# Graph attention on one Trainium2 core: the four turns of a chunk between score matmuls instead of in a row

## The chip, the cores and the metric

The kernel runs on one core of a Trainium2 chip. The metric is the device time of one execution in microseconds (us); less is better. The core's engines work side by side and wait for each other through semaphores: TensorE (PE; its weight loads are listed apart as PEld), VectorE (DVE), ScalarE (ACT), GpSimd (POOL) and SyncE (SP), which issues most of the DMA transfers.

## The reference

4096 nodes with 256 features go through two attention layers and one graph convolution, each behind a layer norm and with a residual. All is float32. What the change touches is the attention layer:

```python
proj = x @ W                          # 4096 x 512
Wh, Ws = jnp.split(proj, 2, axis=-1)
scores = Wh @ Ws.T                    # 4096 x 4096
a = jax.nn.softmax(scores, axis=-1) * adj
out = a @ Wh
out = out + x
return jax.nn.leaky_relu(out, 0.01)
```

The adjacency matrix `adj` (4096 x 4096, of zeros and ones) masks the probabilities after the softmax. The convolution computes `relu(dinv * ((adj + I) @ (dinv * h)) @ weight)`.

## The kernel before

Float32 accuracy comes from splitting: a matrix is held as a high part, rounded to the type that TensorE multiplies in one pass (float32r), and a low part with the rest. A product takes three matmuls: high by high, high by low, low by high (`three_passes`, L220 to L225).

The stages are: layer norm; then for each of the two layers a projection (L1033 to L1069), which makes `wh` and `ws` in both parts, and the attention; last the convolution, which for this adjacency matrix runs in a bf16 form with its own turns (`turn_bf`, L1160) and multiplications (L1176).

**The attention** goes over 32 tiles of 128 rows, and in each tile over 8 chunks of 512 columns. One chunk passes through these operations:

- scores: six matmuls of 128 by 128 by 512 on TensorE, two halves of the features by three passes, summed in one of four PSUM banks (`make_scores`, L1072);
- copy: VectorE copies the bank to the buffer `S` and takes the row maximum along the way (L813);
- exponential on ScalarE, in place (L543), once the maximum over all eight chunks is known (L818);
- mask: GpSimd multiplies the chunk by the adjacency rows (L452) and counts up `masked`;
- turn: four 128 by 128 transposes on TensorE into one of two PSUM banks (`turn`, L980 to L988); the last one counts up `turned`;
- split of the turned chunk: ScalarE casts it to the high part (L488), VectorE subtracts for the low part (L763), which counts up `pt_lo_ready`;
- multiplication by `wh`: four times two matmuls, one of 512 columns (high part by both parts of `wh`, L1003) and one of 256 (low part by the high part, L1007), summed over the tile in one of two PSUM banks (`multiply`, L990).

At the end of a tile VectorE divides by the row sum and adds the residual (`finish_tile`, L829); in every second tile it also compares adjacency pieces with their bf16 copy (L860).

The order on each engine is written out by hand. On TensorE a step (L1087) of tile t and chunk c holds three things: scores that are LEAD = 3 chunks plus one tile ahead, the turns of the next chunk, the multiplication of chunk c:

```python
if more >= 1 and c < last_step_c:
    make_scores(t + 1, 1 - par, c + LEAD, t2 + par)
if more == 2 and c >= last_step_c:
    make_scores(t + 2, par, c - last_step_c, t2 + 1)
if c < CHUNKS - 1:
    pe.wait_ge(masked, n + c + 2)
    turn(par, c + 1, S)
```

`more` is 2 for the tiles 0 to 29 of a layer, 1 for tile 30 and 0 for tile 31, and `last_step_c` is 5, so that tile 30 makes scores in its first five steps and tile 31 in none. Before the steps of a layer TensorE makes the scores of tile 0 and three chunks of tile 1 and turns the first chunk (L1103 to L1117).

The waits that count here are those of TensorE for `scores_copied` (a score bank is free again, L1076), `masked` (L1096, L1099), `pt_lo_ready` (L994) and `acc_free` (L993); of VectorE for `scores_made` and `turned`; of ScalarE for `turned`; and of SP for `scores_made` ahead of the load of a later tile's `wht` (L334).

Of the kernel before, what the change touches and what calls it, by code (L numbers as in the profile page):

```python
# [20 lines left out]
def gnn_kernel(nc, x, adj, w_stack, w_conv, out):  # L21
# [8 lines left out]
    P = 128  # L30
    N, D = x.shape
    LAYERS = w_stack.shape[0]
    TILES = N // P
    DH = D // P
    CW = 512
    CHUNKS = N // CW
# [10 lines left out]
    LEAD = 3  # L47
# [3 lines left out]
    last_step_c = CHUNKS - LEAD  # L51
# [6 lines left out]
    with ctx:  # L58
        def sem(name):
            return ctx.enter_context(nc.semaphore(name))  # L60
# [8 lines left out]
        def sb(name, shape, dt, scope=ctx):  # L69
            return scope.enter_context(nc.sbuf_tensor(name, shape, dt))  # L70
# [16 lines left out]
        ident = sb("ident", [P, P], f32)  # L87
# [17 lines left out]
        ws_hi = sb("ws_hi", [P, DH, N], f32r, layer_scope)  # L105
        ws_lo = sb("ws_lo", [P, DH, N], f32r, layer_scope)
        adj_ring = sb("adj_ring", [P, PIECES, AW], f32, layer_scope)
        wht = sb("wht", [P, 2, 2, DH, P], f32r, layer_scope)
# [15 lines left out]
        S = sb("S", [P, 2, N], f32, attn_scope)  # L124
# [31 lines left out]
        SCORE_BANKS, TURN_BANKS, ACC_BANKS = bank[0:4], bank[4:6], bank[6:8]  # L156
# [27 lines left out]
        wht_landed = [sem(f"wht_landed{p}") for p in range(2)]  # L184
        hres_landed = [sem(f"hres_landed{p}") for p in range(2)]
        adj_landed = [sem(f"adj_landed{q}") for q in range(PIECES)]
        scores_made, scores_copied, neg_max_ready = sem("scores_made"), sem("scores_copied"), sem("neg_max_ready")
        exp_done, masked, deg_counted = sem("exp_done"), sem("masked"), sem("deg_counted")
        turned, pt_hi_ready, pt_lo_ready = sem("turned"), sem("pt_hi_ready"), sem("pt_lo_ready")
# [30 lines left out]
        def three_passes(pe, acc, stationary, moving, start, stop):  # L220

            (s_hi, s_lo), (m_hi, m_lo) = stationary, moving
            pe.matmul(acc, s_hi, m_hi, start=start, stop=False)  # L223
            pe.matmul(acc, s_hi, m_lo, start=False, stop=False)  # L224
            return pe.matmul(acc, s_lo, m_hi, start=False, stop=stop)  # L225
# [753 lines left out]
        def _(pe):  # L979
            def turn(par, c, src):  # L980

                b = c % 2
                for j in range(TPC):
                    ins = pe.transpose(TURN_BANKS[b][:, j * P:(j + 1) * P],  # L986
                                       src[:, par, c * CW + j * P:c * CW + (j + 1) * P], ident[:])
                ins.then_inc(turned, 1)  # L988

            def multiply(n, par, c, g):  # L990

                if c == 0:
                    pe.wait_ge(acc_free, g + 1)  # L993
                pe.wait_ge(pt_lo_ready, n + 1)  # L994
                b = c % 2
                for j in range(TPC):
                    k = c * TPC + j
                    col = slice(j * P, (j + 1) * P)


                    for wide in (True, False) if k == 0 else (False, True):
                        if wide:
                            ins = pe.matmul(ACC_BANKS[par][:, :], pt_hi[:, b, col],  # L1003
                                            wh[:, k, :, :].rearrange("p a d -> p (a d)"),
                                            start=k == 0, stop=k == TILES - 1)
                        else:
                            ins = pe.matmul(ACC_BANKS[par][:, 0:D], pt_lo[:, b, col], wh_hi[:, k, :],  # L1007
                                            start=False, stop=False)
                ins.then_inc(accumulated, 1)

            pe.wait_ge(ident_ready, 1)
            with pe.Fori(0, LAYERS) as l:
# [59 lines left out]
                def make_scores(t, par, c, t2, wait=True):  # L1072

                    n = (l * TILES + t) * CHUNKS + c
                    if wait:
                        pe.wait_ge(scores_copied, n - 3)  # L1076
                    if c == 0:
                        pe.wait_ge(wht_landed[par], (l * (TILES // 2) + t2 + 1) * 16)
                    key = slice(c * CW, (c + 1) * CW)
                    for half in range(DH):  # L1080
                        ins = three_passes(pe, SCORE_BANKS[c % 4][:, :],
                                           (wht[:, par, 0, half, :], wht[:, par, 1, half, :]),
                                           (ws_hi[:, half, key], ws_lo[:, half, key]),
                                           half == 0, half == DH - 1)
                    ins.then_inc(scores_made, 1)

                def step(t, par, t2, more):  # L1087
                    g = l * TILES + t
                    n = g * CHUNKS
                    for c in range(CHUNKS):  # L1090
                        if more >= 1 and c < last_step_c:
                            make_scores(t + 1, 1 - par, c + LEAD, t2 + par)
                        if more == 2 and c >= last_step_c:
                            make_scores(t + 2, par, c - last_step_c, t2 + 1)
                        if c < CHUNKS - 1:
                            pe.wait_ge(masked, n + c + 2)  # L1096
                            turn(par, c + 1, S)
                        elif more:
                            pe.wait_ge(masked, n + CHUNKS + 1)  # L1099
                            turn(1 - par, 0, S)  # L1100
                        multiply(n + c, par, c, g)

                for c in range(CHUNKS):  # L1103
# [14 lines left out]
                with pe.Fori(0, TILES // 2 - 1) as t2:  # L1118
                    for par in range(2):
                        step(t2 * 2 + par, par, t2, 2)  # L1120
                for par in range(2):
                    step(TILES - PAIR + par, par, TILES // 2 - 1, 1 - par)
# [76 lines left out]
            def over_tiles(step):  # L1199
                with pe.Fori(0, TILES // 2 - 1) as t2:  # L1200
                    for par in range(2):
                        step(t2 * 2 + par, par, t2, True)
                for par in range(2):
                    step(TILES - PAIR + par, par, TILES // 2 - 1, par == 0)
# [38 lines left out]
```

## Time and profile before

| | |
|---|---|
| median of 3 runs | 2175.57 us (2174.72 to 2175.7) |
| span of the profiled execution | 2171.8 us |
| what the median has over that span | 3.8 us |
| instructions | 39253 |
| TensorE busy | 2098.9 us (97%) |
| weight loads busy | 1772.9 us (82%) |
| VectorE busy | 1262.3 us (58%) |
| ScalarE busy | 1057.8 us (49%) |
| GpSimd busy | 734.0 us (34%) |
| mean DMA rate | 136 GB/s |

The profile page gives the profiled execution by its span alone, from its first instruction to its last; the times of the runs hold a little more. Busy time is what an engine's records cover. Matmuls are pipelined, so that their records overlap: what one costs is read from the distance of two starts, not from the length of a record. Where the timeline merges several instructions of one line in one row, it gives the first start, the time that they cover together, and their count (x4).

### The profile page before, as it was taken

How to read it: one execution, taken by the hardware profiler on the slowest of the kernel's cores; microseconds unless marked ns; L12 is line 12 of the kernel's file. 1: busy time of each engine (PE TensorE's matmuls, PEld its weight loads, DVE VectorE, ACT ScalarE, POOL GpSimd, SP SyncE). 2: the span in 40 equal slices, each digit the busy share in tenths (PEclk: the TensorE clock that was granted, in tenths of full speed). 3: DMA queues.
4: the chain of work that ended last, by engine and by line, in shares of the span. 5: the costliest groups of instructions: out<-in, count | busy, mean ns of one | idle time of the engine just before them, and what ended most of it. 6: DMA issues, size and time to landing. Idle time of an engine off the chain costs nothing.

```text
span 2171.8 us, 39253 instructions
## 1 busy us (share of the span) xinstructions
PE 2098.9 (97%) x12160; PEld 1772.9 (82%) x12160; DVE 1262.3 (58%) x2683; ACT 1057.8 (49%) x2163; POOL 734.0 (34%) x556
## 2 busy tenths in 40 slices
PE   3999999999999999989999999999999997999999
PEld 2788888888888888868888888888888886777777
DVE  5666666666666666656666666666666665222122
ACT  3644444444444444555444444454544546544443
POOL 6044444444444444402444444444444442000000
PEclk9999999999999999999999999999999998999999
DMA  6844444444444444355444444444444445233332
GB/s 203 242 123 135 126 132 129 126 140 139 131 139 132 143 132 139 121 150 173 132 143 133 139 131 135 126 137 128 129 132 126 134 134 167 67 129 128 125 117 92
DMA packets 176278, 295.38 MB, mean 136 GB/s; under 512 B 13936, under 2 KB 101232, under 8 KB 176240
## 3 DMA queue, kind: packets, MB, share of 16 engines
q1 hardware_dynamic: 151280, 269.79, 40.4%
q10 hardware_dynamic: 24096, 22.03, 3.0%
q0 software_dynamic: 864, 3.15, 0.4%
q8 instruction: 12, 0.20, 0.0%
q14 instruction: 26, 0.21, 0.0%
HBM read 219.41 MB, written 75.50 MB: 136 GB/s over the span
## 4 chain that ended last, share of the span: by engine, by line
PE 93%; DVE 2%; DMA 2%; issue 1%; ACT 1%; SPq 1%; ACTq 0%; DVEq 0%
PE bank L1003 21%; PE bank L225 12%; PE bank L223 12%; PE bank L224 12%; PE bank L1176 11%; PE bank L1007 11%; PE bank L986 10%; PE bank L1163 3%; DMA hch<-h_dram 2%; SPq L292 1%; DVE stats L748 0%; PE bank L1020 0%; PE bank L1131 0%; PE bank L1038 0%; DMA x_all<-in_x_dram 0%
## 5 line engine op out<-in xcount | busy, mean ns | idle before, releaser
L452 POOL TENSOR_TENSOR S<-S,adj_ring 128x512 f32<-128x512 f32 x512 | 696.8, 1361 | 1055.2 <-ACT S L543 1055.2
L1003 PE MATMUL bank<-wh,pt 128*128 128x512 f32 x2048 | 744.2, 395 | 0.0
L488 ACT CAST pt<-bank 128x512 fp32r<-128x512 f32 x512 | 300.2, 586 | 818.0 <-PE bank L986 817.7
L1007 PE MATMUL bank<-wh,pt 128*128 128x256 f32 x2048 | 599.8, 298 | 3.7 <-DVE pt L763 3.5
L813 DVE TENSOR_SCALAR_CACHE_REDUCE S<-bank 128x512 f32<-128x512 f32 x512 | 351.6, 688 | 388.4 <-PE bank L225 386.1
L763 DVE TENSOR_TENSOR pt<-bank,pt 128x512 fp32r<-128x512 f32 x512 | 352.7, 689 | 148.5 <-ACT pt L488 148.5
L1003 PEld LDWEIGHTS bank<-wh,pt 128*128 128x128 f32 x2048 | 385.5, 188 | 63.7
L225 PE MATMUL bank<-ws_hi,wht 128*128 128x512 f32 x1024 | 399.9, 390 | 0.0
L224 PE MATMUL bank<-ws_lo,wht 128*128 128x512 f32 x1024 | 398.4, 389 | 0.0
L223 PE MATMUL bank<-ws_hi,wht 128*128 128x512 f32 x1024 | 398.1, 389 | 0.0
L1007 PEld LDWEIGHTS bank<-wh,pt 128*128 128x128 f32 x2048 | 386.9, 189 | 7.8 <-DVE pt L763 5.3
L543 ACT ACTIVATE S<-S,neg_max 128x512 f32<-128x512 f32 x512 | 371.9, 726 | 11.5 <-DVE neg_max L818 11.5
L986 PEld LDWEIGHTS bank<-ident,S 128*128 128x128 f32 x2048 | 255.8, 140 | 64.2
L986 PE MATMUL bank<-ident,S 128*128 128x128 f32 x2048 | 306.0, 271 | 0.0
L1176 PE MATMUL bank<-wh,pt 128*128 128x512 f32 x1024 | 269.0, 405 | 0.7 <-ACT pt L659 0.7
L224 PEld LDWEIGHTS bank<-ws_lo,wht 128*128 128x128 f32 x1024 | 191.9, 187 | 41.6
L225 PEld LDWEIGHTS bank<-ws_hi,wht 128*128 128x128 f32 x1024 | 192.2, 188 | 40.3
L860 DVE SCALAR_TENSOR_TENSOR adj_ring<-adj_ring,adj_bf 128x1024 f32<-128x1024 f32 x128 | 221.6, 1731 | 3.7
L659 ACT CAST pt<-bank 128x1024 fp32r<-128x1024 bf16 x128 | 129.7, 1014 | 173.5 <-PE bank L1163 173.5
L1176 PEld LDWEIGHTS bank<-wh,pt 128*128 128x128 f32 x1024 | 183.8, 189 | 34.6 <-ACT pt L659 0.8
L223 PEld LDWEIGHTS bank<-ws_hi,wht 128*128 128x128 f32 x1024 | 192.9, 188 | 20.8
L935 DVE TENSOR_TENSOR conv_y<-bank,wh 128x512 f32<-128x512 f32 x32 | 22.1, 692 | 234.8 <-PE bank L1176 234.8
(93 smaller groups left out, 1381.2 us busy)
## 6 DMA issues: line engine op xcount, KB each, us to landing
adj_ring<-in_adj_dram SPq DMA_DIRECT2D x256, 512.0 KB, 4.1
adj_bf_dram<-adj_bf SPq DMA_DIRECT2D x128, 256.0 KB, 3.5
adj_bf_tile<-adj_bf_dram SPq DMA_DIRECT2D x32, 1024.0 KB, 5.3
wht<-wht_dram SPq DMA_DIRECT2D x64, 256.0 KB, 3.3
hch<-h_dram SPq DMA_DIRECT2D x16, 512.0 KB, 4.5
wht_dram<-wt_hi SPq DMA_DIRECT2D x32, 256.0 KB, 2.7
wht_dram<-wt_lo SPq DMA_DIRECT2D x32, 256.0 KB, 3.6
h_res<-h_dram SPq DMA_DIRECT2D x64, 128.0 KB, 3.2
```

The source lines that it names most:

```text
L223: pe.matmul(acc, s_hi, m_hi, start=start, stop=False)
L224: pe.matmul(acc, s_hi, m_lo, start=False, stop=False)
L225: return pe.matmul(acc, s_lo, m_hi, start=False, stop=stop)
L452: pool.tensor_tensor(s, s, adj_ring[:, q, part * CW:(part + 1) * CW], ALU.mult).then_inc(masked, 1)
L488: act.copy(pt_hi[:, par, :], TURN_BANKS[par][:, :]).then_inc(pt_hi_ready, 1)
L543: act.activation(s, s, ACT.Exp, bias=neg_max[:, par:par + 1], accum_out=exp_sum[:, par, c:c + 1]).then_inc(exp_done, 1)
L763: dve.tensor_tensor(pt_lo[:, par, :], TURN_BANKS[par][:, :], pt_hi[:, par, :].bitcast(f32), ALU.subtract).then_inc(pt_lo_ready, 1)
L813: dve.tensor_scalar(S[:, par, c * CW:(c + 1) * CW], SCORE_BANKS[c % 4][:, :], 1.0, None, ALU.mult, ALU.max, accum_out=chunk_max[:, par, c: ...
L986: ins = pe.transpose(TURN_BANKS[b][:, j * P:(j + 1) * P], src[:, par, c * CW + j * P:c * CW + (j + 1) * P], ident[:])
L1003: ins = pe.matmul(ACC_BANKS[par][:, :], pt_hi[:, b, col], wh[:, k, :, :].rearrange("p a d -> p (a d)"), start=k == 0, stop=k == TILES - 1)
L1007: ins = pe.matmul(ACC_BANKS[par][:, 0:D], pt_lo[:, b, col], wh_hi[:, k, :], start=False, stop=False)
L1176: ins = pe.matmul(acc, turned_tile, wh[:, k, :, :].rearrange("p a d -> p (a d)"), start=k == 0, stop=k == TILES - 1)
```

## The change

A new function, `scores_and_turn`, issues a chunk's scores and the turns together: three score matmuls, the wait for `masked`, then turn, score matmul, turn, score matmul, turn, score matmul, turn. Steps that make scores use it; the others keep `turn`. The matmuls, their operands, their banks and the semaphores that they count up are the same. `scores_made` is counted up by the sixth score matmul and `turned` by the fourth turn, as before.

```diff
+                def scores_and_turn(t, par, c, t2, m, turn_par, turn_c):
+
+                    pe.wait_ge(scores_copied, (l * TILES + t) * CHUNKS + c - 3)
+                    if c == 0:
+                        pe.wait_ge(wht_landed[par], (l * (TILES // 2) + t2 + 1) * 16)
+                    acc, key = SCORE_BANKS[c % 4][:, :], slice(c * CW, (c + 1) * CW)
+                    wht_hi, wht_lo = wht[:, par, 0], wht[:, par, 1]
+
+                    def turn_one(j):
+                        return pe.transpose(TURN_BANKS[turn_c % 2][:, j * P:(j + 1) * P],
+                                            S[:, turn_par, turn_c * CW + j * P:turn_c * CW + (j + 1) * P], ident[:])
+
+                    three_passes(pe, acc, (wht_hi[:, 0, :], wht_lo[:, 0, :]),
+                                 (ws_hi[:, 0, key], ws_lo[:, 0, key]), True, False)
+                    pe.wait_ge(masked, m + 1)
+                    turn_one(0)
+                    pe.matmul(acc, wht_hi[:, 1, :], ws_hi[:, 1, key], start=False, stop=False)
+                    turn_one(1)
+                    pe.matmul(acc, wht_hi[:, 1, :], ws_lo[:, 1, key], start=False, stop=False)
+                    turn_one(2)
+                    pe.matmul(acc, wht_lo[:, 1, :], ws_hi[:, 1, key], start=False, stop=True).then_inc(scores_made, 1)
+                    turn_one(3).then_inc(turned, 1)
+
                 def step(t, par, t2, more):
                     g = l * TILES + t
                     n = g * CHUNKS
                     for c in range(CHUNKS):
+                        turn_par, turn_c = (par, c + 1) if c < CHUNKS - 1 else (1 - par, 0)
                         if more >= 1 and c < last_step_c:
-                            make_scores(t + 1, 1 - par, c + LEAD, t2 + par)
-                        if more == 2 and c >= last_step_c:
-                            make_scores(t + 2, par, c - last_step_c, t2 + 1)
-                        if c < CHUNKS - 1:
+                            scores_and_turn(t + 1, 1 - par, c + LEAD, t2 + par, n + c + 1, turn_par, turn_c)
+                        elif more == 2:
+                            scores_and_turn(t + 2, par, c - last_step_c, t2 + 1, n + c + 1, turn_par, turn_c)
+                        elif c < CHUNKS - 1 or more:
                             pe.wait_ge(masked, n + c + 2)
-                            turn(par, c + 1, S)
-                        elif more:
-                            pe.wait_ge(masked, n + CHUNKS + 1)
-                            turn(1 - par, 0, S)
+                            turn(turn_par, turn_c, S)
                         multiply(n + c, par, c, g)
```

## Rows read from the trace of the kernel before

**Rows 1.** The page, busy time of each engine over the whole span.
```profile
PE 2098.9 (97%) x12160; PEld 1772.9 (82%) x12160; DVE 1262.3 (58%) x2683; ACT 1057.8 (49%) x2163; POOL 734.0 (34%) x556
```

**Rows 2.** The page, chain that ended last, by engine.
```profile
PE 93%; DVE 2%; DMA 2%; issue 1%; ACT 1%; SPq 1%; ACTq 0%; DVEq 0%
```

**Rows 3.** Stretch view, 400 to 600 us: busy us by engine, then PEclk, DMA share, GB/s.
```profile
400.00:600.00 200.00, 200.00 (x1130) 171.55 (x1129) 131.75 (x284) 98.44 (x221) 83.23 (x63) 1.00 0.43 133
```

**Rows 4.** Waits of TensorE over the whole span, its attention line.
```profile
PE bank L1007 <- DVE pt L763: 3.5, 4, 1.0
```

**Rows 5.** Timeline of TensorE matmuls, one step: start, duration in us.
```profile
507.04 0.39 PE L223 MATMUL bank<-ws_hi,wht 128*128 128x512 f32 x1
...
508.17 0.39 PE L225 MATMUL bank<-ws_hi,wht 128*128 128x512 f32 x1
508.40 0.60 PE L986 MATMUL bank<-ident,S 128*128 128x128 f32 x4
508.75 0.36 PE L1007 MATMUL bank<-wh,pt 128*128 128x256 f32 x1
508.95 0.40 PE L1003 MATMUL bank<-wh,pt 128*128 128x512 f32 x1
509.19 0.28 PE L1007 MATMUL bank<-wh,pt 128*128 128x256 f32 x1
...
510.23 0.39 PE L223 MATMUL bank<-ws_hi,wht 128*128 128x512 f32 x1
```

**Rows 6.** Line L986: durations in ns, min/median/max, first and last start.
```profile
L986 PE MATMUL bank<-ident,S x2048: 270/272/273, 116.9 to 1811.5; 128*128 128x128 f32 x187
```

**Rows 7.** Timeline of weight loads (PEld) around the same turns.
```profile
508.17 0.59 PEld L986 LDWEIGHTS bank<-ident,S 128*128 128x128 f32 x4
508.73 0.19 PEld L1007 LDWEIGHTS bank<-wh,pt 128*128 128x128 f32 x1
508.84 0.19 PEld L1003 LDWEIGHTS bank<-wh,pt 128*128 128x128 f32 x1
```

**Rows 8.** Timeline of TensorE in the second projection, turns ahead of a 128x512 matmul.
```profile
938.58 1.04 PE L1038 MATMUL bank<-ident,wt_raw 128*128 128x128 f32 x8
...
939.68 0.40 PE L224 MATMUL bank<-ht_lo,w_hi 128*128 128x512 f32 x1
```

**Rows 9.** Timeline of TensorE at the first attention layer's start.
```profile
116.94 0.60 PE L986 MATMUL bank<-ident,S 128*128 128x128 f32 x4
...
117.61 0.39 PE L224 MATMUL bank<-ws_lo,wht 128*128 128x512 f32 x1
...
118.76 0.60 PE L986 MATMUL bank<-ident,S 128*128 128x128 f32 x4
```

**Rows 10.** Timeline of the other engines in the step of rows 5.
```profile
508.60 0.69 DVE L813 TENSOR_SCALAR_CACHE_REDUCE S<-bank 128x512 f32<-128x512 f32 x1 [0.77 <-PE bank L225]
...
509.04 0.59 ACT L488 CAST pt<-bank 128x512 fp32r<-128x512 f32 x1 [1.90 <-PE bank L986]
...
509.72 0.69 DVE L763 TENSOR_TENSOR pt<-bank,pt 128x512 fp32r<-128x512 f32 x1 [0.42 <-ACT pt L488]
...
510.41 1.29 POOL L452 TENSOR_TENSOR S<-S,adj_ring 128x512 f32<-128x512 f32 x1 [1.90 <-ACT S L543]
```

**Rows 11.** Timeline of GpSimd at the first layer's start.
```profile
116.15 2.54 POOL L452 TENSOR_TENSOR S<-S,adj_ring 128x512 f32<-128x512 f32 x2
```

**Rows 12.** Timeline of VectorE and TensorE in a step behind a tile's closing work.
```profile
532.12 0.67 DVE L813 TENSOR_SCALAR_CACHE_REDUCE S<-bank 128x512 f32<-128x512 f32 x1
...
532.72 0.69 DVE L763 TENSOR_TENSOR pt<-bank,pt 128x512 fp32r<-128x512 f32 x1
...
534.30 0.36 PE L1007 MATMUL bank<-wh,pt 128*128 128x256 f32 x1
```

**Rows 13.** Timeline of TensorE in the last stage, bf16 turns.
```profile
2061.12 0.62 PE L1163 MATMUL bank<-ident_bf,adj_bf_tile 128*128 128x128 bf16 x8
```

**Rows 14.** Line L1163 (bf16 turns): durations in ns, min/median/max.
```profile
L1163 PE MATMUL bank<-ident_bf,adj_bf_tile x1024: 217/219/248, 1862.1 to 2163.1; 128*128 128x128 bf16 x171
```

## The prediction

> **What bounds the kernel now.** I read the totals first, then the chain of waits, one stretch of the attention stage, TensorE's own waits, and last its matmuls one by one. TensorE is busy for 97% of the span [rows 1] and the chain that ended last is TensorE for 93% [rows 2]. In a stretch deep inside the first attention layer it is busy for all 200 of 200 us, at a granted clock of 1.00, the 2.4 GHz level, while VectorE has 132 us of work, ScalarE 98 and GpSimd 83 [rows 3]. In the list of what TensorE waited for, the only group of an attention line is the multiplication waiting for the low part of the turned probabilities, four times, 3.5 us in all [rows 4]. No row says that it waited for the mask of GpSimd. So the end is set by the sum of the intervals from one matmul's start to the next, and the change is worth what it does to those.
>
> Inside one step [rows 5] the six score matmuls start 0.226 us apart (507.04 to 508.17, five intervals, 1.13 us), the first turn starts 0.23 after the last of them, and the four turns together take 0.60 us. One turn's record lasts 0.272 [rows 6], so their starts are (0.60 - 0.272) / 3 = 0.109 apart and the last starts at 508.73. Step follows step every 3.19 us (507.04 to 510.23), with no gap.
>
> Why 0.109? The weight loads [rows 7] answer: each one starts when the matmul before it starts, never two ahead. The load of the first turn begins at 508.17 with the last score matmul and is hidden by its 0.23 us; the load behind the last turn begins at 508.73, and the next one only at 508.84, 0.11 later. A turn is too short to hide the load behind it, so what follows a turn comes 0.11 later, whatever it is: here that follower is already an ordinary multiplication, not a turn. Its record starts at 508.75, only 0.02 after the turn, but lasts 0.36 where the others of its line last 0.28, and its successor starts at 508.95, 0.22 after the turn [rows 5]: 0.11 for the load and 0.11 for the multiplication itself.
>
> **The change, part by part.**
>
> *Order of TensorE.* Nothing is added or removed: six score matmuls, four turns, eight multiplications per step, each with its own weight load, before and after. From the start of the first score matmul to the start of the last turn:
> - before: five score-to-score intervals, one score-to-turn, three turn-to-turn, 1.13 + 0.23 + 0.328 = 1.688 us;
> - after: two score-to-score, one score-to-turn, and three pairs "turn, score, turn", 0.452 + 0.23 + 3d. The last turn is followed by the same multiplication as before.
>
> So a step changes by 3 x (d - 0.226 - 0.109). In words: three turns whose loads were exposed now hide behind score matmuls, but three score matmuls that stood behind score matmuls now stand behind turns, and their loads are exposed instead. That is zero but for what a switch of kind costs. For d I have these rows:
> - *Score after turn.* The projection has eight turns followed by a 128x512 matmul of the score's shape [rows 8]: the last turn starts at 938.58 + 1.04 - 0.272 = 939.35, the second matmul at 939.68: 0.33, against 0.109 + 0.226 = 0.335. No surcharge.
> - *Turn after score.* 0.23 against 0.226 [rows 5], so about 0.004 more. With no surcharge on the other side, d = 0.109 + 0.23 = 0.339.
> - *The same two lines, once in each layer.* At the layer's start the first turns stand directly before score matmuls [rows 9]: last turn 116.94 + 0.60 - 0.272 = 117.27, second score matmul 117.61, which is 0.34. With the 0.004 of a turn behind it, d = 0.344. The stretch up to the next turn takes 1.49 where 0.109 + 1.13 + 0.23 = 1.469, so about 0.02 is lost over six matmuls.
>
> I take d = 0.3415, the middle of the two near readings: 3 x 0.0062 = 0.0186 us per step. How many steps: with scores ahead there are 30 tiles of 8 steps and 5 steps of the tile before the last, 245 a layer, 490 in all; the other 22 turn groups keep the old form. 490 x 0.0186 = 9.1 us. With d = 0.339 it is 5.4 us, with 0.344 it is 12.8; if each of the three switches lost the whole 0.02 of the layer's start, some 35. From below, a score matmul whose load was as cheap as that of a bf16 turn would give a gain; that is the first rival.
>
> *The wait for the mask* (L1096 before) moves ahead of three score matmuls, 3 x 0.226 = 0.68 us earlier. Behind it stand those three matmuls, the turns, and through them everything of the step. In the steady state the mask that ends at 511.70 (510.41 + 1.29) belongs to the chunk of which the turn comes two steps after 508.40, at 514.78 [rows 5, 10]: 3.08 us of room. The least room in a step with scores is the layer's first: two masks from 116.15 for 2.54 us, the first over by about 117.43 [rows 11], its turn at 118.76 [rows 9], 1.33 us; 0.65 remain. I cost this at nothing; cover gone would mean up to 0.68 us in each step.
>
> *`scores_made` comes three turns later,* 3 x 0.109 = 0.33 us, behind it VectorE's score copy (L813) and, in VectorE's order, the subtraction (L763) that the next multiplication needs. Now the copy starts at 508.60 and the subtraction at 509.72, after ScalarE's cast (509.04 for 0.59) [rows 10]. A copy from 508.93 is over at 509.62, its read of the accumulator at about 509.70: the subtraction keeps its place. It waited 0.42 us for the cast, and that idle time takes up the delay. In the busiest step VectorE is late anyway, by the tile's closing work: copy at 532.12, subtraction 532.72 to 533.41, multiplication at 534.30 [rows 12], 0.89 of room. Zero again. `turned` comes as late in its step as before, so ScalarE's order is untouched. SP's wait on `scores_made` ahead of a weight tile's load moves by 0.33 us, for a tile needed a whole tile of eight steps later: nothing. No DMA, no instruction of POOL, ACT or SP is moved.
>
> *Sum.* The profiled span is 2171.8 us; the median of the runs, 2175.57, stands 3.8 above it. 2171.8 + 9.1 = 2180.9, plus 3.8: **2184.7 us**, 0.4% slower. A measurement of this kernel tells about 0.2%, 4.4 us, from no change.
>
> **The rivals.**
>
> *The exposed loads do vanish (faster).* If a score matmul's load could run while the turn's predecessor still streams, a turn between score matmuls would cost its own streaming alone. The bf16 turns of the last stage show what 128 columns take with a quick load: eight in 0.62 us with records of 0.219 [rows 13, 14], so 0.057 apart. Then 3 x (0.109 - 0.057) x 490 = 76 us are saved: about 2099. It decides if the follower of a turn comes sooner than 0.109. For it: the 0.02 us after which the multiplication's record begins. Against it: the longer record gives all of it back, and the loads [rows 7] go one at a time. Chance 0.07.
> The Trainium skill, TensorE: Matmul & The Clock Gate, in Part 2 on what happens when a matmul is issued, says that TensorE pulls weight loads ahead of matmuls in flight, so that the next weights load while this matmul runs; by that rule read without a limit the change would be this rival. The trace agrees for one load ahead and no more.
>
> *No switch cost at all (no change).* d = 0.335; the 0.004 of score-to-turn belongs to something else, such as the end of the accumulation before it. Time 2175.6, up to 2180 within 0.2%. Against it: 0.23 against 0.226 returns in each step I read. Chance 0.21.
>
> *A wait in the middle of the scores (much slower).* The mask or the low part comes late because something now collides, and PE stands. It takes 1.4 us more than now for the mask. 0.1 us in each step would be 49 us, 2225. Chance 0.04.
>
> **How the numbers follow.** Forecast (a switch cost of 5 to 20 us) 0.68, no change 0.21, the gain 0.07, a new wait 0.04. So slower 0.72, same 0.21, faster 0.07. The range takes the forecast with both ends of d, the rival without switch cost, and about half of the 35 us bound: 2175.5 to 2195. It leaves out the gain, the wait and the tail of the switch cost.
>
> **What would show it.** Right: TensorE still busy for 200 of 200 us, first turn to next score matmul's successor 0.34, the step 3.19 to 3.23 instead of 3.19, VectorE's wait for ScalarE's cast smaller, its copy 0.33 later in the step. Wrong: a weight load that starts two matmuls ahead, a step under 3.18, or a wait of TensorE for the mask or the low part beyond the 3.5 us.

## The result and the profile after

The changed kernel takes 2187.0 us in the median of four runs (2186.65 to 2188.17), the kernel before 2175.14: a ratio of 1.0057, with an interval of 1.0043 to 1.0072. It is slower by 11.9 us. The forecast was 2184.7, in a range of 2175.5 to 2195.

The profiled execution is the slowest of the four, 2188.17 us with a span of 2186.3; that is 14.5 more than the span before. Its first multiplication of the first layer starts at 120.93 us where it was 119.12, which is 1.8 us from ahead of the change. From the first multiplication to the last, each layer's attention takes 809.4 us instead of 802.9, twice 6.5.

From the page of the changed kernel, the totals and VectorE's subtraction (busy, mean ns, then the idle time ahead of it and what ended it); then the stretch of [rows 3], and the wait of [rows 4]:

```profile
PE 2112.7 (97%) x12160; PEld 1740.9 (80%) x12160; DVE 1257.1 (58%) x2683; ACT 1057.2 (48%) x2163; POOL 734.5 (34%) x556
...
L763 DVE TENSOR_TENSOR pt<-bank,pt 128x512 fp32r<-128x512 f32 x512 | 352.7, 689 | 43.4 <-ACT pt L488 16.1
```

```profile
400.00:600.00 200.00, 200.00 (x1119) 165.76 (x1118) 128.91 (x281) 96.97 (x218) 84.49 (x63) 1.00 0.43 132
```

```profile
PE bank L1007 <- DVE pt L763: 3.5, 4, 1.0
```

TensorE is still busy for 200 of 200 us at the full clock, and its one wait of an attention line is the same 3.5 us to the digit. So nothing new is waited for. VectorE's subtraction waited 148.5 us for ScalarE's cast on the page of before, and 16.1 now. Its line on the page of before:

```profile
L763 DVE TENSOR_TENSOR pt<-bank,pt 128x512 fp32r<-128x512 f32 x512 | 352.7, 689 | 148.5 <-ACT pt L488 148.5
```

The matmuls of one step, the counterpart of [rows 5] (L1096 is a turn, L1103, L1105 and L1107 are the last three score matmuls):

```profile
508.81 0.39 PE L223 MATMUL bank<-ws_hi,wht 128*128 128x512 f32 x1
509.04 0.39 PE L224 MATMUL bank<-ws_lo,wht 128*128 128x512 f32 x1
509.26 0.39 PE L225 MATMUL bank<-ws_hi,wht 128*128 128x512 f32 x1
509.50 0.27 PE L1096 MATMUL bank<-ident,S 128*128 128x128 f32 x1
509.52 0.48 PE L1103 MATMUL bank<-ws_hi,wht 128*128 128x512 f32 x1
509.84 0.27 PE L1096 MATMUL bank<-ident,S 128*128 128x128 f32 x1
509.87 0.48 PE L1105 MATMUL bank<-ws_lo,wht 128*128 128x512 f32 x1
510.18 0.27 PE L1096 MATMUL bank<-ident,S 128*128 128x128 f32 x1
...
510.53 0.27 PE L1096 MATMUL bank<-ident,S 128*128 128x128 f32 x1
...
512.72 0.27 PE L1096 MATMUL bank<-ident,S 128*128 128x128 f32 x1
```

The untouched intervals stand: 0.23 from score to score and 0.23 to the first turn. Turn to turn, over one score matmul, it is 0.34, 0.34 and 0.35. The step, first turn to first turn, is 512.72 - 509.50 = 3.22 where it was 3.19. Over the steps between 240 and 840 us the mean step is 3220.0 ns, against 3193.3 before; the three pairs average 342.9, 344.6 and 343.7 ns. The prediction's d, 0.3415, is 0.3437 in the mean, and 3 x (0.3437 - 0.335) = 0.026 is nearly the whole of the step's 0.0267. 490 steps of that are 13.1 us.

The weight loads, as in [rows 7], and the other engines, as in [rows 10], of the step before:

```profile
509.27 0.14 PEld L1096 LDWEIGHTS bank<-ident,S 128*128 128x128 f32 x1
509.50 0.19 PEld L1103 LDWEIGHTS bank<-ws_hi,wht 128*128 128x128 f32 x1
509.63 0.15 PEld L1096 LDWEIGHTS bank<-ident,S 128*128 128x128 f32 x1
509.84 0.19 PEld L1105 LDWEIGHTS bank<-ws_lo,wht 128*128 128x128 f32 x1
```

```profile
507.50 0.69 DVE L813 TENSOR_SCALAR_CACHE_REDUCE S<-bank 128x512 f32<-128x512 f32 x1 [1.73 <-PE bank L1107]
507.61 0.58 ACT L488 CAST pt<-bank 128x512 fp32r<-128x512 f32 x1 [1.92 <-PE bank L1096]
...
508.30 0.69 DVE L763 TENSOR_TENSOR pt<-bank,pt 128x512 fp32r<-128x512 f32 x1
```

The copy (L813) begins 1.2 us after the step's first turn where it began 0.2 after it, and the subtraction (L763) follows the copy with no gap, 0.11 behind the end of the cast.

### The profile page after: what moved, and what is told of

It is laid out like the page before. It is cut to its first block, busy times and chain, and to the rows that moved or that the text cites. A ratio compares the mean times of both kernels' runs of the same rounds, so it can differ in the third digit from the quotient of the medians.

```text
span 2186.3 us, 39253 instructions
## 1 busy us (share of the span) xinstructions
PE 2112.7 (97%) x12160; PEld 1740.9 (80%) x12160; DVE 1257.1 (58%) x2683; ACT 1057.2 (48%) x2163; POOL 734.5 (34%) x556
## 4 chain that ended last, share of the span: by engine, by line
PE 93%; DVE 2%; DMA 2%; issue 1%; ACT 1%; SPq 1%; ACTq 0%; DVEq 0%
PE bank L1003 21%; PE bank L1197 11%; PE bank L1007 11%; PE bank L1096 10%; PE bank L223 7%; PE bank L225 7%; PE bank L224 7%; PE bank L1105 5%; PE bank L1107 5%; PE bank L1103 5%; PE bank L1184 3%; DMA hch<-h_dram 2%; SPq L292 1%; DVE stats L748 0%; PE bank L1020 0%
## 5 line engine op out<-in xcount | busy, mean ns | idle before, releaser
L813 DVE TENSOR_SCALAR_CACHE_REDUCE S<-bank 128x512 f32<-128x512 f32 x512 | 351.7, 688 | 511.0 <-PE bank L1107 497.7
L1096 PE MATMUL bank<-ident,S 128*128 128x128 f32 x1960 | 529.7, 270 | 0.0
L763 DVE TENSOR_TENSOR pt<-bank,pt 128x512 fp32r<-128x512 f32 x512 | 352.7, 689 | 43.4 <-ACT pt L488 16.1
L1096 PEld LDWEIGHTS bank<-ident,S 128*128 128x128 f32 x1960 | 276.4, 141 | 19.1
L1105 PE MATMUL bank<-ws_lo,wht 128*128 128x512 f32 x490 | 234.8, 479 | 0.0
L1107 PE MATMUL bank<-ws_hi,wht 128*128 128x512 f32 x490 | 234.7, 479 | 0.0
L1103 PE MATMUL bank<-ws_hi,wht 128*128 128x512 f32 x490 | 234.5, 478 | 0.0
L225 PE MATMUL bank<-ws_hi,wht 128*128 128x512 f32 x534 | 209.0, 391 | 0.0
L224 PE MATMUL bank<-ws_lo,wht 128*128 128x512 f32 x534 | 207.7, 389 | 0.0
L223 PE MATMUL bank<-ws_hi,wht 128*128 128x512 f32 x534 | 207.4, 388 | 0.0
```

Of the source, the lines that this page charges most:

```text
L763: dve.tensor_tensor(pt_lo[:, par, :], TURN_BANKS[par][:, :], pt_hi[:, par, :].bitcast(f32), ALU.subtract).then_inc(pt_lo_ready, 1)
L813: dve.tensor_scalar(S[:, par, c * CW:(c + 1) * CW], SCORE_BANKS[c % 4][:, :], 1.0, None, ALU.mult, ALU.max, accum_out=chunk_max[:, par, c: ...
L1096: return pe.transpose(TURN_BANKS[turn_c % 2][:, j * P:(j + 1) * P], S[:, turn_par, turn_c * CW + j * P:turn_c * CW + (j + 1) * P], ident[:])
L1105: pe.matmul(acc, wht_hi[:, 1, :], ws_lo[:, 1, key], start=False, stop=False)
```

## The experiments

The first theory after the result (A) was the prediction's, read as a rule: each run of turns between other matmuls costs a step 0.0267 / 3 = 0.009 us, wherever it stands. Its rivals were the early wait for the mask or the interrupted accumulation (B), and the later `scores_made` (C). For these the body of `scores_and_turn` became a loop over an order, S for a score matmul, T for a turn, w for the wait:

```diff
-                    three_passes(pe, acc, (wht_hi[:, 0, :], wht_lo[:, 0, :]),
...
-                    turn_one(3).then_inc(turned, 1)
+                    passes = [(h, s, m) for h in range(DH) for s, m in ((0, ws_hi), (0, ws_lo), (1, ws_hi))]
+                    for what in "SSSwTTTTSSS":
+                        if what == "w":
+                            pe.wait_ge(masked, m_wait + 1)
+                        elif what == "S":
+                            h, s, moving = passes[scored]
+                            ins = pe.matmul(acc, wht[:, par, s, h, :], moving[:, h, key],
+                                            start=scored == 0, stop=scored == 5)
...
```

Each kernel's row in this table has its time against the runs of before on the same chip, and the mean step in the trace between 240 and 840 us (before: 3193.3 ns; the changed kernel: 3220.0).

| kernel | median us | before us | ratio, interval | step ns |
|---|---|---|---|---|
| one_run_middle | 2188.79 | 2174.05 | 1.0066, 1.0053 to 1.008 | 3226.6 |
| two_runs | 2196.96 | 2174.05 | 1.0106, 1.009 to 1.0121 | 3240.8 |
| three_runs | 2187.0 | 2174.05 | 1.006, 1.0047 to 1.0074 | 3220.8 |
| early_wait | 2173.51 | 2174.05 | 0.9996, 0.9987 to 1.0005 | 3193.3 |
| late_signal | 2175.29 | 2175.0 | 0.9999, 0.999 to 1.0008 | 3193.3 |
| turns_first | 2193.05 | 2175.0 | 1.0083, 1.0069 to 1.0097 | 3232.8 |
| half_load_apart | 2201.29 | 2175.0 | 1.0118, 1.0102 to 1.0133 | 3248.3 |
| half_load_row | 2186.78 | 2175.0 | 1.0053, 1.0038 to 1.0069 | 3217.5 |
| plain_row | 2189.75 | 2174.33 | 1.0073, 1.0058 to 1.0088 | 3229.2 |
| plain_apart | 2211.83 | 2174.33 | 1.0169, 1.0153 to 1.0185 | 3271.6 |
| narrow_then_wide | 2189.52 | 2174.33 | 1.0066, 1.0052 to 1.008 | 3224.5 |
| plain_half_apart | 2139.81 | 2175.05 | 0.9837, 0.982 to 0.9853 | 3123.3 |

### Where the turns stand: one, two and three runs of turns

```diff
-                    for what in "SSSwTSTSTST":     # the changed kernel
+                    for what in "SSSwTTTTSSS":     # one_run_middle
+                    for what in "SSSwTTSSSTT":     # two_runs
+                    for what in "SSSwTSTSSTT":     # three_runs
```

One run in the middle:

> Order of a step: three score matmuls, the wait for the mask, all four turns in a row, the other three score matmuls, the multiplication. Theory A (each additional run of turns costs about 0.009 us a step, 0.0267 / 3, whatever its place; 490 steps, 4.4 us a run): still one run of turns, so 2175, within 2 us of before, and the step at 3.19 to 3.20 us. Theory B (the 12 us come from the wait for the mask or from an accumulation that is interrupted): both are here as in the changed kernel, so 2182 to 2188. Theory C (they come from scores_made counted up later, VectorE's copy colliding with the cast and the multiplication): here scores_made comes even later than in the changed kernel relative to the turns, so 2187 or more.

Two runs:

> Three score matmuls, wait, two turns, three score matmuls, two turns. Theory A: one run of turns more than before, 4.4 us: 2179 to 2180, step 3.202 us. Theory B: the wait and the interrupted accumulation as in the changed kernel, so about 2187. Theory C: scores_made 0.22 us later than before instead of 0.33, so about two thirds of the 12 us, 2183.

Three runs:

> Three score matmuls, wait, turn, score matmul, turn, two score matmuls, two turns. Theory A: two runs of turns more than before, 8.8 us: 2183 to 2185, step 3.211 us. Theory B: about 2187. Theory C: scores_made 0.22 us later as with two runs, so the same time as that kernel, 2183 or less.

Theory A falls. With all turns in one run, as many runs as before, the kernel is slower by 14.7 us, where A forecast no loss; with two runs by 22.9, which is outside the forecasts of all three theories; with three by 13.0, with four by 11.9. The intervals of one, three and four runs overlap, so that these can't be ranked, but two runs cost more than any of them. The step of one_run_middle shows where its time lies. Here are parts of two of its steps:

```profile
504.39 0.39 PE L1105 MATMUL bank<-ws_hi,wht 128*128 128x512 f32 x1
504.62 0.39 PE L1105 MATMUL bank<-ws_lo,wht 128*128 128x512 f32 x1
504.84 0.39 PE L1105 MATMUL bank<-ws_hi,wht 128*128 128x512 f32 x1
505.07 0.60 PE L1096 MATMUL bank<-ident,S 128*128 128x128 f32 x4
...
510.82 0.40 PE L1105 MATMUL bank<-ws_hi,wht 128*128 128x512 f32 x1
511.06 0.40 PE L1105 MATMUL bank<-ws_lo,wht 128*128 128x512 f32 x1
511.29 0.40 PE L1105 MATMUL bank<-ws_hi,wht 128*128 128x512 f32 x1
511.53 0.60 PE L1096 MATMUL bank<-ident,S 128*128 128x128 f32 x4
511.88 0.48 PE L1105 MATMUL bank<-ws_hi,wht 128*128 128x512 f32 x1
512.20 0.39 PE L1105 MATMUL bank<-ws_lo,wht 128*128 128x512 f32 x1
```

The turns in a row keep their 0.60, and from the last of them (511.53 + 0.60 - 0.27 = 511.86) to the second score matmul behind them it is 0.34, as at the layer's start [rows 9]. But in the second of these steps the first three score matmuls, which stand behind a multiplication as they always did, are 0.24 and 0.23 apart, not 0.226, and the first turn follows 0.24 after the third, not 0.23. In the first step they keep the intervals of before. The kernel has both sorts of step, mostly by turns: of 185 steps between 240 and 840 us, 93 have 0.226, 0.227 and 0.231, as before, and 92 have about 0.236, 0.233 and 0.237. In two_runs a score matmul and a multiplication take longer too:

```profile
506.79 0.40 PE L1105 MATMUL bank<-ws_hi,wht 128*128 128x512 f32 x1
507.03 0.40 PE L1105 MATMUL bank<-ws_lo,wht 128*128 128x512 f32 x1
...
509.45 0.40 PE L1003 MATMUL bank<-wh,pt 128*128 128x512 f32 x1
509.69 0.28 PE L1007 MATMUL bank<-wh,pt 128*128 128x256 f32 x1
```

507.03 - 506.79 is 0.24, and from the 512-column multiplication at 509.45 to the next one's start it is 0.24 as well, not 0.23. Matmuls with the same operands and the same neighbours as before take longer because of an order that is changed elsewhere in the step. So no sum of fixed prices per pair of neighbours gives these times; in the changed kernel it held because there only the three pairs moved.

### The wait and the signal

```diff
-                    for what in "SSSwTSTSTST":
+                    for what in "SSSwSSSTTTT":     # early_wait
```

> The order of before, all six score matmuls and then the four turns in a row, but with the wait for the mask ahead of the fourth score matmul. Theory A: 2175, within 1.5 us of before. Theory B, as far as the wait is meant: up to 2187. Theory C: 2175.

No difference that can be measured, and a step of 3193.3 ns, that of before. The wait ahead of the fourth score matmul costs nothing in this order. For the signal, the order of before with the count moved to the third turn:

```diff
+                    for what in "SSSSSSwTTTT":     # late_signal
...
-                            if scored == 6 and not False:
+                            if scored == 6 and not True:
...
-                            if turned_so_far == 3 and False:
+                            if turned_so_far == 3 and True:
                                 ins.then_inc(scores_made, 1)
```

> The order of before, but scores_made is counted up by the third turn instead of the sixth score matmul, about 0.33 us later, so that VectorE's copy begins as late as in the changed kernel. Theory D (what costs is the order on TensorE alone, in steps that are not the same for each switch): 2174, step 3.193 us. Theory C (the later copy costs): 2182 to 2187, step 3.21 to 3.22.

Again the time of before. In its trace the copy begins at 509.07, 0.52 after the first turn, instead of 0.20:

```profile
508.55 0.60 PE L1096 MATMUL bank<-ident,S 128*128 128x128 f32 x4
...
509.07 0.69 DVE L813 TENSOR_SCALAR_CACHE_REDUCE S<-bank 128x512 f32<-128x512 f32 x1 [1.09 <-PE bank L1096]
...
509.18 0.59 ACT L488 CAST pt<-bank 128x512 fp32r<-128x512 f32 x1 [1.90 <-PE bank L1096]
...
509.87 0.69 DVE L763 TENSOR_TENSOR pt<-bank,pt 128x512 fp32r<-128x512 f32 x1
```

The subtraction starts 1.32 after the first turn, as it did in [rows 10] against [rows 5]. Theory C falls, and what B said of the wait, as far as the order of before can show it: neither was moved by itself in the changed order. TensorE's order is left, and of theory B the interrupted accumulation.

```diff
+                    for what in "wTTTTSSSSSS":     # turns_first
```

> The wait and the four turns in a row at the head of the step, then the six score matmuls uninterrupted, then the multiplication. One run of turns, followed by score matmuls as in the kernel with all turns in the middle, but no accumulation is interrupted. If the interruption of the score accumulation costs: 2174 to 2176, as before. If it is the score matmuls behind a turn that run longer (as at the layer's start, where 1.49 us stood for 1.469): 0.02 us a step more, 2184 or so, up to the 2189 of that kernel.

It is slower by 18 us, beyond both forecasts, though no accumulation is interrupted. The kernel one_run_middle, where it is, is slower by 14.7, and the two intervals overlap. So the interruption isn't needed for the loss.

### Is it the weight load behind a turn?

The prediction held that a turn's follower waits for its own weight load. Halving that load should then halve the wait:

```diff
+                            rows_kept = P // 2 if scored in (3, 4) else P
-                            ins = pe.matmul(acc, wht[:, par, s, h, :], moving[:, h, key],
+                            ins = pe.matmul(acc[0:rows_kept, :], wht[:, par, s, h, 0:rows_kept], moving[:, h, key],
                                             start=scored == 0, stop=scored == 5)
```

In the changed kernel's order:

> The changed kernel's order; the fourth and fifth score matmul take only 64 of their 128 stationary columns, so their weight load has half the columns, and the second half of the features is left out for half of the rows in these two passes. Their streams of 512 columns stay. If the load behind a turn is what is exposed (the prediction's account): two of the three turn-score-turn pairs shrink from 0.344 to about 0.29, 0.107 us a step, 490 steps: 52 us less than the changed kernel, 2135. If the load is not what the follower of a turn waits for (the rival that exposed loads vanish, or a fixed time of the turn): 2187, as the changed kernel.

In the order of before:

> The same shortened loads of the fourth and fifth score matmul in the order of before, where they stand behind score matmuls. If loads behind a 512-column matmul are hidden: 2174, step 3.19 us, no gain from half a load. If loads are never fully hidden: some of the same gain, down to 2122.

Nothing is gained in either; both are slower than the same order with full loads, by 14 and 12 us, which no expectation had. The timeline of half_load_apart around one pair, matmuls (PE) and weight loads (PEld):

```profile
508.76 0.28 PE L1096 MATMUL bank<-ident,S 128*128 128x128 f32 x1
508.76 0.14 PEld L1106 LDWEIGHTS bank<-ws_hi,wht 128*64 128x64 f32 x1
...
508.87 0.14 PEld L1096 LDWEIGHTS bank<-ident,S 128*128 128x128 f32 x1
509.11 0.27 PE L1096 MATMUL bank<-ident,S 128*128 128x128 f32 x1
```

The load of the score matmul is recorded with 0.14 instead of 0.19, and the next load begins 0.11 after the turn where it began 0.13 after it in the changed kernel, yet turn to turn is 0.35. Either a load of 64 columns holds its place as long as one of 128, or the turn itself takes the 0.11. To tell these apart, the turns were replaced by ordinary matmuls of the same size (the turned probabilities are left out in these three kernels):

```diff
-                        return pe.transpose(TURN_BANKS[turn_c % 2][:, j * P:(j + 1) * P],
-                                            S[:, turn_par, turn_c * CW + j * P:turn_c * CW + (j + 1) * P], ident[:])
+                        return pe.matmul(TURN_BANKS[turn_c % 2][:, j * P:(j + 1) * P], ws_lo[:, 0, j * P:(j + 1) * P],
+                                         ws_lo[:, 1, c * CW + j * P:c * CW + (j + 1) * P], start=True, stop=True)
```

> The order of before; each turn is replaced by an ordinary matmul of 128 columns in float32r, with its own load of 128 columns (operands from the low part of ws, so the turned probabilities are left out). If the follower of a short matmul waits for its own weight load (the prediction's account), these start 0.108 to 0.117 apart as the turns do: about 2175, up to 2190 if the step loses its even rhythm. If 0.108 is the turn's own time, whatever the load: an ordinary 128-column matmul should need about half of it (the bf16 turns' 0.057), 4 x 0.05 x 490 = 98 us less, about 2077 to 2095.

> The same replacement in the changed kernel's order. Account by loads: pairs of 0.34 as with turns, about 2187. Account by the turn's own time: pairs of about 0.29, about 2090 to 2107.

> As plain_apart, and the fourth and fifth score matmul take only 64 of their 128 stationary columns, as in half_load_apart. If any weight load holds up the follower of a short matmul for about 0.108 us, whatever its columns: pairs of 0.34 as in plain_apart, 2205 to 2220. If a load of 64 columns does take half as long, and it was the turn's own 0.108 that hid this in half_load_apart: the pairs behind the first two short matmuls shrink to about 0.29, 2 x 0.05 x 490 = 49 us less than plain_apart, about 2163.

With full loads an ordinary short matmul is no cheaper than a turn, in a row or apart (15 and 37 us slower than before; of plain_apart, 2187 was expected). A pair of plain_apart, with a load of 128 columns:

```profile
507.90 0.22 PE L1096 MATMUL bank<-ws_lo 128*128 128x128 f32 x1
507.91 0.19 PEld L1105 LDWEIGHTS bank<-ws_hi,wht 128*128 128x128 f32 x1
...
508.01 0.19 PEld L1096 LDWEIGHTS bank<-ws_lo 128*128 128x128 f32 x1
508.25 0.22 PE L1096 MATMUL bank<-ws_lo 128*128 128x128 f32 x1
```

The next load begins 0.11 after the short matmul (0.108 behind the load of 128, in the mean), and the pair is 0.35. With the halved loads it is cheaper: plain_half_apart takes 72 us less than plain_apart, where 49 was expected, and 35 less than before. The two pairs make up 0.115 us of the 0.148 by which its step is shorter than that of plain_apart; the rest lies in other intervals.

```profile
508.82 0.22 PE L1096 MATMUL bank<-ws_lo 128*128 128x128 f32 x1
508.82 0.13 PEld L1106 LDWEIGHTS bank<-ws_hi,wht 128*64 128x64 f32 x1
...
508.88 0.19 PEld L1096 LDWEIGHTS bank<-ws_lo 128*128 128x128 f32 x1
509.10 0.22 PE L1096 MATMUL bank<-ws_lo 128*128 128x128 f32 x1
...
509.39 0.22 PE L1096 MATMUL bank<-ws_lo 128*128 128x128 f32 x1
...
509.74 0.22 PE L1096 MATMUL bank<-ws_lo 128*128 128x128 f32 x1
```

Behind the first two short matmuls the load has 64 columns: the next load begins 0.06 later, and the pairs are 509.10 - 508.82 = 0.28 and 0.29. Behind the third it has 128, and the pair is 0.35. So behind an ordinary short matmul the load of 128 columns is what holds up the follower, and one of 64 holds it for 0.06 at most; the short matmul itself may take as long, as the bf16 turns are 0.057 apart [rows 13, 14]. With a turn in its place half_load_apart gained nothing. So what kept it from gaining was the turn: a float32 turn of 128 columns holds TensorE for about 0.108 us by itself, with a load of 64 columns behind it as with one of 128. For a turn both limits are the same size, so that a row of turns could not tell them apart. The Trainium skill, TensorE: Matmul & The Clock Gate, in Part 2 under LDWEIGHTS, gives a load's time as its columns divided by 1.2 GHz, which makes an estimate of 107 ns for 128 columns and 53 for 64. The 108 ns of plain_apart agree; the 0.06 us of plain_half_apart leave room for 53 ns but don't test it.

### A version that might beat both

If intervals depended on neighbours alone, sorting the multiplications would gain:

```diff
-                    for wide in (True, False) if k == 0 else (False, True):
+                for j, wide in [(0, True)] + [(j, False) for j in range(TPC)] + [(j, True) for j in range(1, TPC)] if c == 0 else [(j, w) for w in (False, True) for j in range(TPC)]:
```

> The order of before, with the eight multiplications of a step sorted: first the four of 256 columns, then the four of 512 (in a tile's first chunk one of 512 leads). In before a 512 ahead of a 256 takes 0.230, a score matmul ahead of another 0.226, the 256s 0.117. If an interval depends on the two neighbours alone: 3 x 0.004 us a step less, 5 to 6 us, 2169. If the step's even rhythm counts, which the orders tried so far lost: slower, 2185 to 2197.

It is slower by 15 us. Part of its step (L1000 wide multiplications, L1102 scores, L1093 turns):

```profile
503.95 1.08 PE L1000 MATMUL bank<-wh,pt 128*128 128x512 f32 x4
504.87 0.40 PE L1102 MATMUL bank<-ws_hi,wht 128*128 128x512 f32 x1
...
506.26 0.60 PE L1093 MATMUL bank<-ident,S 128*128 128x128 f32 x4
```

Four wide ones take 504.87 - 503.95 = 0.92, 0.230 each and not 0.226, and the six score matmuls behind them, unchanged in order and operands, take 1.39 from 504.87 to the first turn where it was 1.36. No version that keeps the whole computation is faster than the kernel before by more than the noise.

## Why the prediction was right, point by point

- **TensorE's intervals set the end.** Right: busy for 200 of 200 us before and after, no new wait, and the step's 0.0267 us times 490 is 13.1 us, against the 12.9 by which the two layers' attention grew.
- **The order: zero but for what a switch costs.** Right in sign and nearly in size. The term was 3 x 0.0062 = 0.0186 us a step and measured 0.0267; d was 0.3415 and measured 0.3437, within the two readings 0.339 and 0.344 and next to the upper one, the layer's start, which was the row most like it. That it came so near is in part luck, as told below the list.
- **Why it is zero.** Wrong: "A turn is too short to hide the load behind it, so what follows a turn comes 0.11 later". half_load_apart shows that a shorter load brings nothing behind a turn, and plain_half_apart that it does behind an ordinary matmul. The turn's own 0.108 is carried to wherever the turn goes. Either account gives zero, because a turn and the load of 128 columns behind it take the same time; that the number held with the wrong account is luck. Nor does each load start with the record of the matmul before it: the one at 508.84 [rows 7] comes 0.09 after the record at 508.75 [rows 5].
- **"what a switch of kind costs".** As a price for each switch it fell: one to four runs of turns cost 14.7, 22.9, 13.0 and 11.9 us, and sorting the multiplications, with no turn moved, cost 15. What keeps its price is the seam itself: from a turn over one score matmul to the next start it is 0.340 to 0.345 us, each a mean between 240 and 840 us, in the changed kernel, one_run_middle, two_runs, three_runs and turns_first, against 0.335 for the two intervals apart. The sum was good for this change because here the other intervals kept their length; as theory A, the same rule was off by some 14 us for one_run_middle and 17 for two_runs. Why a score matmul behind a turn takes these 0.008 us more was not tested.
- **The wait for the mask at nothing.** Right: TensorE waits no longer than before, and early_wait, in the order of before, costs nothing.
- **`scores_made` 0.33 later at nothing.** Right, shown by late_signal in the order of before; the subtraction took the place that the forecast gave it, and VectorE's wait for the cast went from 148.5 to 16.1 us.
- **The rivals.** That the loads behind the turns vanish would have made the pairs 0.283; they are 0.344. That no switch costs anything needed 0.335. A wait in the middle of the scores did not appear; the 1.4 us that it was said to take does not come out of the prediction's rows, which leave the mask 3.08 - 0.68 = 2.40 us in the steady state.

**The luck in the size.** "No surcharge" for a score behind a turn was read from a merged row of two decimals [rows 8]. The row of the projection's last turn alone, and that of the second matmul behind it, are

```profile
939.34 0.27 PE L1038 MATMUL bank<-ident,wt_raw 128*128 128x128 f32 x1
...
939.68 0.40 PE L224 MATMUL bank<-ht_lo,w_hi 128*128 128x512 f32 x1
```

so that it is 0.34 and not 0.33. To the nanosecond it is 0.343, and 0.344 at the layer's start. With the 0.004 for the turn behind, the prediction's own rule would then have given a d of 0.347 to 0.348, some 17 to 19 us in all. In the changed kernel the surcharge lies where the lower reading had none, 0.008 or 0.009 us on the score behind a turn, and the turn behind that score adds no more.

## What to carry to other kernels

Before moving a short operation between long ones to hide something, ask what in its interval is its own: a float32 turn of 128 columns kept its 0.108 us in a row and apart. Where an engine is busy all of the time and its order is all that changes, the step's length is the thing to read, over a whole step and not at the seam alone: of the ten kernels here that keep the turns and change the order, a load, the wait or the signal, the changed kernel among them, eight lost 24 to 55 ns of 3193 a step, some of it in matmuls that no edit touched. A record that starts early, as the score matmul's 0.02 us after a turn, is no gain; the interval to the next start decides.

## What was not expected of the hardware

The steps of before, early_wait and late_signal repeat to the nanosecond, 3193 or 3194 each between 240 and 840 us, whatever the other engines do in them, with 0.226 between score matmuls. Every other order or load length settled in another pattern: 3219 to 3220 in the changed kernel, 3240 with 3247 once a tile in two_runs, from 3213 to 3250 in one_run_middle, mostly 3218 and 3235 by turns; turns_first goes between 3219 and 3247 in the same way. In two_runs, and in the longer steps of one_run_middle, score matmuls stand 0.23 to 0.24 apart, with the same operands and the same neighbours as where they stand 0.226 apart. Shortening two hidden loads by half even cost 24 ns a step (half_load_row). The granted clock was 1.00 in the stretches read. What couples a matmul's length to the order elsewhere in the step stays open; the runs show only that the early wait and the late signal cost nothing in the order of before, and that the loss comes without an interrupted accumulation too.
